# Two-layer graph attention with a mixer and experts: edges held in step order from the first stage, softmax weights kept on chip

**Profile.** One profiled execution on the slowest core, in us unless ns is written; L12 is line 12 of the kernel. 1 busy time (PEld: TensorE's weight loads), 2 busy tenths in 40 slices (PEclk: granted clock), 3 DMA queues, 4 the chain that ended last, 5 costly groups with the idle time before them and its releaser, 6 DMA issues. The chain is left out here.

```text
span 6623.6 us, 141691 instructions
## 1 busy us (share of the span) xinstructions
PE 5425.0 (82%) x34911; PEld 4315.6 (65%) x34911; DVE 3611.9 (55%) x7024; ACT 2712.1 (41%) x6976; POOL 3332.2 (50%) x3577
## 2 busy tenths in 40 slices
PE   4792888888888888885948888888888868999999
PEld 3691666666666666663836666666656637888888
DVE  5786555565555655555866666555565653222222
ACT  4000444444444444442025555555555533333333
POOL 4402666666666666662147777777777750000000
PEclk8895777777777777778979999999999978999999
DMA  6551333333333333333824333333343341000000
GB/s 210 133 181 55 92 98 95 97 98 94 99 95 96 97 96 95 95 97 82 282 71 116 114 114 115 113 114 114 114 115 114 114 121 42 6 6 5 6 6 6
DMA packets 292582, 631.35 MB, mean 95 GB/s; under 512 B 80902, under 2 KB 159505, under 8 KB 292410
## 3 DMA queue, kind: packets, MB, share of 16 engines
q0 software_dynamic: 162080, 431.46, 23.0%
q1 hardware_dynamic: 116410, 195.02, 8.8%
q10 hardware_dynamic: 14048, 4.37, 0.6%
HBM read 582.31 MB, written 48.27 MB: 95 GB/s over the span
## 5 line engine op out<-in xcount | busy, mean ns | idle before, releaser
L877 POOL DMA_INDIRECT g_row<-ztab,g_idx x1616 | 1541.4, 954 | 667.6 <-issue 478.2
L1023 PE MATMUL g_ps<-g_scaled,g_onehot 128*128 128x258 f32 x3232 | 1496.5, 557 | 350.5 <-DVE acc L1108 234.9
L877 POOL DMA_INDIRECT w_row<-ztab,w_idx x1616 | 1535.5, 950 | 486.2 <-issue 428.9
L1313 PE MATMUL w_ps<-w_scaled,w_onehot 128*128 128x257 f32 x3232 | 1122.8, 440 | 353.6 <-ACT w_scaled L1245 243.4
L1108 DVE TENSOR_TENSOR acc<-acc,g_ps 128x258 f32 x1616 | 683.3, 423 | 930.9 <-PE g_ps L1023 805.0
L1245 ACT ACTIVATE w_scaled<-w_row,ex 128x256 f32<-128x256 f32 x1616 | 812.4, 508 | 870.8 <-DMA w_row<-ztab,w_idx 867.2
L1389 DVE TENSOR_TENSOR acc<-acc,w_ps 128x257 f32 x1616 | 682.0, 422 | 763.7 <-PE w_ps L1313 687.2
L969 ACT ACTIVATE g_scaled<-g_row,ex 128x128 f32<-128x128 f32 x3232 | 984.6, 389 | 120.0 <-DMA g_row<-ztab,g_idx 94.2
L1023 PEld LDWEIGHTS g_ps<-g_scaled,g_onehot 128*128 128x128 f32 x3232 | 671.2, 256 | 507.9 <-ACT g_scaled L969 342.8
L1313 PEld LDWEIGHTS w_ps<-w_scaled,w_onehot 128*128 128x128 f32 x3232 | 528.8, 202 | 680.1 <-ACT w_scaled L1245 543.7
L1029 PEld LDWEIGHTS g_pK<-g_v,g_KF 128*128 128x128 f32 x3178 | 774.3, 270 | 198.0 <-issue 58.9
(11 more groups left out here) (408 smaller groups left out, 6625.2 us busy)
## 6 DMA issues: line engine op xcount, KB each, us to landing
l_loa<-src_lo_d SPq DMA_DIRECT2D x98, 512.0 KB
l_lob<-src_lo_d SPq DMA_DIRECT2D x98, 512.0 KB
g_row<-ztab,g_idx POOLq DMA_INDIRECT x1616
w_row<-ztab,w_idx POOLq DMA_INDIRECT x1616
xtab<-acc SPq DMA_DIRECT2D x1, 6400.0 KB, 27.3
ztab<-zs SPq DMA_DIRECT2D x50, 128.0 KB, 1.7
g_x<-xtab SPq DMA_DIRECT2D x50, 128.0 KB
ztab<-z_zs SPq DMA_DIRECT2D x50, 128.0 KB
```

Of the source, the lines that this page charges most:

```text
L877: pool.indirect_dma_start(G[n][:, :], None, ztab, bass.IndirectOffsetOnAxis(ap=idx[:, slot, first + n:first + n + 1], axis=0)).then_inc(s_ ...
L1023: pe.matmul(ps[n % NB][:, :], OH[:, m, :], GS[:, m, :], start=True, stop=True).then_inc(s_mm, 1)
L1313: pe.matmul(ps[n % NB][:, :], OH[:, m, :], GS[:, m, :], start=True, stop=True).then_inc(s_mm, 1)
```

**Timings so far.**

| what | us |
| --- | --- |
| time before, median of 3 runs | 6619.33 |
| lowest to highest | 6614.94 to 6633.13 |
| the profiled execution | 6625.46 |
| its span | 6623.6 |

**Computes.**

```python
def gat_layer(x, W, a_l, a_r, b, src, dst, num_nodes):   # layer 1: 2 heads of 128; layer 2: 1 head of 256
    z = (x @ W).reshape(num_nodes, heads, d)
    el = jnp.einsum('nhd,hd->nh', z, a_l)
    er = jnp.einsum('nhd,hd->nh', z, a_r)
    e = el[src] + er[dst]
    e = jnp.where(e > 0, e, 0.2 * e)
    m = jax.ops.segment_max(e, dst, num_segments=num_nodes)
    ex = jnp.exp(e - m[dst])
    s = jax.ops.segment_sum(ex, dst, num_segments=num_nodes)
    alpha = ex / s[dst]
    out = jax.ops.segment_sum(z[src] * alpha[:, :, None], dst, num_segments=num_nodes)
    return out + b[None, :, :]

xn = layernorm(x)
x = x + gnn(xn, src, dst) + mix(xn)      # gnn: gat_layer, relu, gat_layer; mix: higher-order linear attention
return x + ffn(layernorm(x))             # ffn: 8 experts, weighted by a softmax
```

**Change tried.** The tiles of `src` and `dst` are fetched in step order early in the first stage, straight into whole rows (step = 13 x partition + column), and `src_of`, `dst_of`, the scan marks and the index rows for the one-hot matmuls are made from them; the 26 transposes of this run on PE in the middle of the projection. The softmax thus works on 1612 steps in place of 1563 tiles, which makes 101 units of 16 in place of 98 in each layer. Its weights are transposed from the row layout into `T["ex"]` by PE and ACT, one head while DVE scans the next, with no store and no fetch. Transposes ahead of the scans go four to a PSUM bank with one copy for four. Two rows of ones in `far` are loaded by DMA, not set by DVE.

```diff
@@ -34,7 +34,7 @@
...
+UNITS = (STEPS + UA - 1) // UA
 SLOTS = 4
...
@@ -254,20 +256,17 @@
                 pool.wait_ge(s_io, 5)
 
                 pool.wait_ge(s_tiles, 1)
-                pool.wait_ge(s_dw, 5 * 16)
+                pool.wait_ge(s_dw, 2 * 16)
+                for j in range(JT):
+                    off = bass.IndirectOffsetOnAxis(ap=T["tile_of"][:, j:j + 1], axis=0)
+                    for name, rows_of in (("dst", dst_rows), ("src", src_rows)):
+                        pool.indirect_dma_start(rows_of[:, j * P:j * P + P], None, D[name].rearrange("(t e) -> t e", e=P), off).then_inc(s_ge, 16)
                 for k in range(NT):
                     g = k // NG
                     if k % NG == 0 and g >= 2:
                         pool.wait_ge(s_u, g - 1)
                     pool.indirect_dma_start(GR[g % 2][:, k % NG, :], None, D["dst"].rearrange("(t e) -> t e", e=P),
                                             bass.IndirectOffsetOnAxis(ap=T["row_tile"][:, k:k + 1], axis=0)).then_inc(s_gr[g % 2], 16)
-                for j in range(JT):
-                    if j >= NE:
-                        pool.wait_ge(s_m, j - NE + 1)
-                    off = bass.IndirectOffsetOnAxis(ap=T["tile_of"][:, j:j + 1], axis=0)
-                    for a, name in enumerate(("src", "dst")):
-                        pool.indirect_dma_start(GE[j % NE][:, a, :], None, D[name].rearrange("(t e) -> t e", e=P),
-                                                off).then_inc(s_ge[j % NE], 16)
 
             @block.sync
             def _(sp):
@@ -286,9 +285,12 @@
...
                 for a, b in ((D["src"], sf), (D["dst"], df)):
                     sp.dma_start(a.rearrange("(p c) -> p c", c=COLS), b[:, :]).then_inc(s_dw, 16)
-                sp.dma_start(D["window"][1:1 + P * COLS].rearrange("(p c) -> p c", c=COLS), df[:, :]).then_inc(s_dw, 16)
-                sp.dma_start(D["window"][0:1].rearrange("(a c) -> a c", a=1), ends[:, 0:1]).then_inc(s_dw, 16)
-                sp.dma_start(D["window"][1 + P * COLS:2 + P * COLS].rearrange("(a c) -> a c", a=1), ends[:, 1:2]).then_inc(s_dw, 16)
+                sp.wait_ge(s_zero, 1)
+                sp.dma_start(D["er1"].rearrange("(p c) h -> p (c h)", c=COLS), zero[:, :]).then_inc(s_ez, 16)
+                for h in range(2):
+                    half = D["er2"][h * P * COLS // 2:(h + 1) * P * COLS // 2, :]
+                    sp.dma_start(half.rearrange("(p c) h -> p (c h)", c=COLS // 2), zero[:, :]).then_inc(s_ez, 16)
+                sp.dma_start(D["ones"].rearrange("(p c) -> p c", p=P), ones_b[:, 0:SLOTS * UA]).then_inc(s_dz, 16)
...
-                sp.dma_start(dx[:, :], bass.AP(w.tensor, 0, [[COLS, P], [1, COLS + 2]])).then_inc(s_b, 16)
...
+                sp.wait_ge(s_tiles, 1)
+                sp.dma_start(D["block_of"].rearrange("(p c) -> p c", c=JT), brow_i[:, :]).then_inc(s_wb, 16)
+                sp.wait_ge(s_wb, 16)
+                sp.dma_start(T["block_of"][:, :], D["block_of"].rearrange("(a c) -> a c", a=1)).then_inc(s_wb, 16)
...
@@ -395,22 +395,39 @@
...
                 norms(0, K)
-                ch.link(dve.tensor_scalar(wi[:, :], si[:, :], P - 1, None, ALU.bitwise_and))
                 shifts(1, 0, K)
...
+                dve.wait_ge(s_ge, 2 * JT * 16)
+                ch.inc(dve.tensor_tensor(local.rearrange("p (j e) -> p j e", e=P), dst_rows.rearrange("p (j e) -> p j e", e=P),
+                                         bcast(T["first_node"][:, :], P), ALU.subtract))
+                ch.link(dve.tensor_copy(wi[:, :], src_rows[:, :]))
+                dve.sem_inc(s_l, 1)
+                ch.inc(dve.tensor_scalar(di[:, :], wi[:, :], P - 1, None, ALU.bitwise_and))
+                ch.link(dve.tensor_scalar(wi[:, :], wi[:, :], 7, None, ALU.arith_shift_right))
+                ch.inc(dve.tensor_copy(wb[:, 0, :], di[:, :]))
+                ch.link(dve.tensor_copy(hi[:, :], wi[:, :]))
                 shifts(2, K, NT)
+                ch.link(dve.tensor_scalar(hi[:, :], hi[:, :], float(MID), None, ALU.subtract))
+                ch.inc(dve.tensor_copy(wb[:, 1, :], hi[:, :]))
+                ch.link(dve.scalar_tensor_tensor(out=wb[:, 2, :], in0=hi[:, :], scalar=1.0, in1=hi[:, :], op0=ALU.add, op1=ALU.mult))
+                dve.sem_inc(s_kz, 1)
+                ch.inc(dve.tensor_scalar(T["first_dst"][:, :], dst_rows[:, 0:1], float(N - 1), None, ALU.min))
+                for k in range(JS):
+                    a, b = 2 * k, min(2 * k + 2, JT)
+                    dve.wait_ge(s_m, k + 1)
+                    for part, to in enumerate((T["src_of"], T["dst_of"])):
+                        dve.tensor_copy(to[:, :].rearrange("p (r j) -> p j r", j=JT)[:, a:b, :], pp[k % 2][:, 0:b - a, part, :]).then_inc(s_r, 1)
+                dve.wait_ge(s_b, 32)
+                dve.wait_ge(s_ez, 48)
+                ch.inc(dve.tensor_tensor(T["same"][:, :], dx[:, 0:COLS], dx[:, 1:1 + COLS], ALU.is_equal))
+                ch.link(dve.tensor_tensor(T["starts"][:, :], dx[:, 0:COLS], dx[:, 1:1 + COLS], ALU.not_equal))
+                ch.link(dve.tensor_scalar(T["starts"][:, :], T["starts"][:, :], -BIG, None, ALU.mult))
+                ch.link(dve.tensor_reduce(T["chain"][:, 0:1], T["starts"][:, :], AX_X, ALU.add))
 
...
@@ -429,27 +446,14 @@
...
+                ch.link(dve.tensor_tensor(pos[:, :], pos[:, :], block0[:, :], ALU.add))
                 ch.link(dve.tensor_tensor(pos[:, :], pos[:, :], equal[:, :], ALU.add))
...
-                ch.inc(dve.tensor_tensor(T["same"][:, :], dx[:, 0:COLS], dx[:, 1:1 + COLS], ALU.is_equal))
-                for a, b, c in ((T["starts"], 0, 1), (T["ends"], 2, 1)):
-                    ch.link(dve.tensor_tensor(a[:, :], dx[:, b:b + COLS], dx[:, c:c + COLS], ALU.not_equal))
-                    ch.link(dve.tensor_scalar(a[:, :], a[:, :], -BIG, None, ALU.mult))
-                for a, n in ((T["starts"], 0), (T["ends"], 1)):
-                    ch.link(dve.tensor_reduce(T["chain"][:, n:n + 1], a[:, :], AX_X, ALU.add))
-                dve.wait_ge(s_bt, 1)
-                ch.link(dve.tensor_copy(brow_i[:, :], pt[0:JT, :]))
-                dve.sem_inc(s_br, 1)
-                for j in range(JT):
-                    dve.wait_ge(s_ge[j % NE], 32 * (j // NE + 1))
-                    dve.tensor_scalar(GE[j % NE][:, 1, :], GE[j % NE][:, 1, :], T["first_node"][:, j:j + 1], None,
-                                      ALU.subtract).then_inc(s_l, 1)
-                    dve.wait_ge(s_m, j + 1)
-                    dve.tensor_copy(T["src_of"][:, j * P:j * P + P], pp[:, 0, :]).then_inc(s_r, 1)
-                    dve.tensor_copy(T["dst_of"][:, j * P:j * P + P], pp[:, 1, :]).then_inc(s_r, 1)
-                dve.wait_ge(s_r, 2 * JT)
+                ch.link(dve.tensor_tensor(T["ends"][:, :], dx[:, 2:2 + COLS], dx[:, 1:1 + COLS], ALU.not_equal))
+                ch.link(dve.tensor_scalar(T["ends"][:, :], T["ends"][:, :], -BIG, None, ALU.mult))
+                ch.link(dve.tensor_reduce(T["chain"][:, 1:2], T["ends"][:, :], AX_X, ALU.add))
...
@@ -479,24 +485,26 @@
...
+                def pairs(first, last_):
+                    with pe.Fori(first, last_) as i:
+                        for u in range(2):
+                            turn(i * 2 + (u + 1), 1 - u)
+                            project(i * 2 + u, u)
+
                 turn(0, 0)
-                with pe.Fori(0, PAIRS - 1) as i:
-                    for u in range(2):
-                        turn(i * 2 + (u + 1), 1 - u)
-                        project(i * 2 + u, u)
+                pairs(0, K)
+                for k in range(JS):
+                    pe.wait_ge(s_l, 1)
+                    if k >= 2:
+                        pe.wait_ge(s_r, 2 * k - 2)
+                    for j in range(2 * k, min(2 * k + 2, JT)):
+                        for a, rows_of in enumerate((src_rows, local)):
+                            mm = pe.transpose(pp[k % 2][:, j % 2, a, :], rows_of[:, j * P:j * P + P], ident[:, :])
+                    mm.then_inc(s_m, 1)
+                pairs(K, PAIRS - 1)
                 turn(NT - 1, 1)
                 project(NT - 2, 0)
                 project(NT - 1, 1)
-
-                pe.wait_ge(s_tiles, 1)
-                pe.transpose(pt[0:JT, :], bf[:, :], ident[:, :]).then_inc(s_bt, 1)
-                for j in range(JT):
-                    pe.wait_ge(s_l, j + 1)
-                    if j:
-                        pe.wait_ge(s_r, 2 * j)
-                    for a in range(2):
-                        mm = pe.transpose(pp[:, a, :], GE[j % NE][:, a, :], ident[:, :])
-                    mm.then_inc(s_m, 1)
                 pe.wait_ge(s_nw, 32)
                 for n in range(8):
...
@@ -512,6 +520,17 @@
...
+
+                def neighbours():
+                    act.wait_ge(s_ge, 2 * JT * 16)
+                    act.dma_start(dx[1:P, 0:1], dx[0:P - 1, COLS:COLS + 1]).then_inc(s_b, 16)
```

(166 more changed lines are left out.)

39 lines of the change are left out of this document (10 added, 29 removed).

**Estimate beforehand.** The change was taken to act on serial stretches between the untouched long gather stages and experts, savings coming off the end. Sum: 34 + 23 + 8 + 22 + 18 - 14 = 91 us less, 6528 us, range 6497 to 6572.

**Effect.** The edit saved 1.1% of the run time.

The changed kernel took 6545.54 us (median; 6540.57 to 6549.86) against 6619.59 us for the kernel before (four runs; the table above has the median of three of them): a ratio of 0.9885, 95% interval 0.9867 to 0.9902, 74 us less. The forecast was 91 us less.

The account below looks back on a forecast made before the run.

Parts of the forecast that it names:

- the weights no longer go through DRAM: After the last exponential: about 7 us each replaces DVE's waits and copies; 34 us less in layer 1, 23 in layer 2.
- Transposes four to a bank: PE's transposes ahead of the scans: handshakes of 11.4 us cut to a few, 5 and 3 us less.
- The memsets: Two one-row memsets cost 13.8 us in both layers; DMA of ones takes back some 3: 22 us less for both.
- The first stage: Pairwise fetch, the chain from 150 to 200 us, moved ahead; projection held up some 15 us; 18 us less.
- The extra units: Three added units of 64 matmuls in each layer, 2.9 and 1.9 us each: 14 us more.
- The long stages: The long gather stages and the experts, claimed untouched by the change.
- The way in which it could have ended slower: Projection stalls cancel what is freed and gather loops lose some 2%: about 6640 us; slower by over 0.3% 0.03.

**Why the forecast came out nearly right, and which terms were off.**

The forecast was 6528 us with a range of 6497 to 6572; measured were 6545.54 us. The direction and the place of the main gain were right. Two terms of the sum were too large and one was too small, and they make up most of the 17 us between.

**Main cause of the gain: the weights no longer go through DRAM.** The step said 34 us less in layer 1 and 23 in layer 2, as the interval from the last exponential to the first fetch of node rows was filled by a store, 13 rounds of indirect fetches, transposes and copies, with nothing else to do. Measured were 34.7 and 22.9 us less (43.5 to 8.8 us and 31.7 to 8.8 us). With the way through DRAM alone put back in the changed kernel, these intervals were 43.3 and 31.4 us again and the kernel took 6596.98 us: 51 of the 74 us are gone. The time was not in the amount of work: ACT's copies of one head now take 3.9 us, DVE's took 5.5 us for both heads. It was in the chain store, fetch, transpose, copy. In layer 1 GpSimd set its pace: it issued 26 indirect fetches (13 tiles, two heads), one every 1.25 us with no wait for data or for a buffer, 32.2 of the 43.5 us. In layer 2 it issued 13 within 20.9 us and waited 8.2 us of these for PE to free a buffer. The page "DMA: Bandwidth & Descriptors" of the Trainium skill, section "Latency and other measured facts", speaks of about 2 us as the fixed cost of a DMA, mostly the round trip to memory. The indirect fetches of tiles in the kernel before took 2.4 to 2.6 us from issue to landing, a little more; in layer 1 this time was exposed only behind the last fetch, issued at 634.7 us and transposed at 637.3.

That the terms of 34 and 23 us fit within 1 us is partly luck. The forecast took as the old interval only DVE's waits and copies, 41.4 and 29.6 us, where from the last exponential to the first fetch it was 43.5 and 31.7; and it put about 7 us in their place, where 8.8 were measured. The two errors, of about 2 us each, cancel.

**Transposes four to a bank.** Forecast were 5 and 3 us less, measured 4.2 and 2.6. The size was about right, but the row behind it was misread: of the 11.4 us that PE was idle before these transposes, called handshakes, 7.1 were one wait during DVE's two scans of `er` and 2.4 the start of the block. What counted was DVE's side in layer 1: its 12 waits of 0.36 us, 4.4 in all, became 2.2, and the rest came from 8 copies in place of 26. No run undid this part alone.

**The memsets: this step was mis-sized.** The forecast took their 13.8 us in each layer as exposed, less some 3 for the load of ones, 22 us for both. Measured were 8.2 and 6.3, 14.5 us in all. Each softmax begins with a store of 6400 node terms of 16 bytes. While it runs the DMA engines are full and move next to nothing; windows of the changed kernel in layer 2, and then of the kernel before under its two one-row memsets of layer 1 (DMA share and GB/s are the last two columns):

```profile
core 0: us, PE busy (x) PEld busy (x) DVE busy (x) ACT busy (x) POOL busy (x), PEclk, DMA share, GB/s
3058.00:3060.00 2.00, 0.00 (x0) 0.00 (x0) 1.73 (x10) 0.00 (x0) 1.69 (x2) 0.50 2.12 4
3060.00:3062.00 2.00, 0.00 (x0) 0.00 (x0) 0.73 (x4) 0.00 (x0) 1.39 (x3) 0.50 1.81 5
3062.00:3064.00 2.00, 0.00 (x0) 0.00 (x0) 0.00 (x0) 0.00 (x0) 1.69 (x2) 0.50 1.91 39
...
3070.00:3072.00 2.00, 0.00 (x0) 0.00 (x0) 0.00 (x0) 0.00 (x0) 1.55 (x2) 0.50 0.96 341
```

```profile
200.00:210.00 10.00, 0.00 (x0) 0.00 (x0) 8.24 (x2) 0.00 (x0) 7.56 (x9) 0.50 1.53 9
210.00:220.00 10.00, 0.00 (x0) 0.00 (x0) 8.24 (x2) 0.00 (x0) 7.57 (x8) 0.50 0.08 2
```

In the changed kernel the first load of source indices of layer 2 is issued at 3057.4 us and DVE gets it at 3072.8; in the kernel before it was issued after the memsets, at 3122.9, and was there at 3127.4. The memsets had covered the store. Without them DVE waits 8.7 us (layer 1) and 12.0 us (layer 2) for the index load. With the store moved into the middle of the loop, these waits fell to 1.1 and 1.2 us, and with the memsets put back to 0.45 us in layer 2. The load of ones, which was the forecast's only deduction, stood unmoved in the kernel with the store in the loop, so it is not what DVE waits for. But there the store stopped the loop of units, by 10.4 and 15.2 us: in both places tried it delayed the loads that were due. The same page, section "Issuing engines are not separate DMA queues", says that DMAs started by different engines run on the same 16 DMA engines and interleave. The trace agrees: the store is issued by ACT, and the loads that it delays by SyncE.

**The first stage: right in direction, too large by 3 us, for a reason the forecast had not seen.** The forecast was 18 us less, with 15 us of delay in the projection; measured were 15.1 less. The projection hardly suffered: ACT's last copy of this stage, which had started at 197.2 us, started at 163.7, 33.5 us earlier. What ended the stage was another chain, through DVE, whose first row comparison had moved from 93.4 to 120.2 us. DVE stood 17.3 us for PE to come to the new transposes, and the row comparisons were queued behind that wait; GpSimd stood 25.2 us for the first comparison before it could fetch further rows. With two groups of comparisons moved ahead of that wait, the first stage ended 14.7 us earlier still and the kernel took 6534.81 us (6528.84 to 6537.02). No run put the old order of the edges back, so that the 15.1 us come from the earlier fetches is read from the two traces only.

**The extra units.** Three more units in each layer were put at 8.7 and 5.6 us, by the rate of matmuls; the stretch grew by 8.3 and 8.9 us. The term for layer 2 was too small by 3 us, and not by scatter alone: the three other kernels that leave this loop as it is took 7.9 to 11.9 us more than the kernel before. In the trace of the changed kernel DVE waits 3.0 us for the last unit but one, on a gap of PE of 2.2 us for which the profile shows no releaser, in the part of the loop that is now written out for five units and not for two. No run was made on it, and the cause is open.

**The long stages.** They were taken as unchanged. From the first fetch of layer 1 to the softmax of layer 2 the changed kernel took 5.8 us more. No effect of the change is shown by that: the four kernels of the experiments, which leave this stretch alone, took 2.2 to 17.1 us less than the kernel before. From the first fetch of layer 2 to the end it took 4.5 us less, and here the traces point the other way: all five kernels with the change took 3230.0 to 3232.6 us against 3235.6, and their gather loop of layer 2 took 2025.9 to 2026.9 us from first to last fetch against 2030.9. A small gain there may belong to the change; there is one trace of the kernel before, and the cause is open.

**The way in which it could have ended slower**, a stalled projection and a gather loop slower by 2%, did not occur: the two gather loops, of 2336.6 and 2030.9 us, differed by 0.2% each, one up and one down. Its price was also put a little high: 2% of these loops are 87 us, and with the 18 us of the first stage lost that gives 6633 us, not 6640.

**What to carry to other kernels.**

A short serial stretch is worth what lies between two events on its chain, not what its busiest instruction takes; here 57.6 us came from two intervals with 5.5 and 3.8 us of DVE work in them. Where an engine issues many fetches in such a stretch, count them: 26 at 1.25 us each were 32.5 us. Before an engine's instruction is removed, look at what else runs under it: memsets that held DVE for 17.3 us in each layer, waits between them included, hid a store of small pieces, and 8.2 and 6.3 us came back. And when an early load is used in the middle of another engine's program, check what is queued in order behind the wait for it.

**What the runs showed of the hardware.**

- While a store of 6400 pieces of 16 bytes (100 KB) ran, the DMA engines were held for some 8 us at a share of 1.7 to 2.2 and 4 to 49 GB/s (changed kernel, layer 1, 188 to 196 us). A load of 512 KB that another engine issued behind it was there after 15.4 us; with the store under the memsets it took 4.5 us (both layer 2). The page "DMA: Bandwidth & Descriptors" of the Trainium skill, section "Why small descriptors are slow (HBM only)", names a fixed cost of each packet and descriptor; no run here separates it.
- ACT's copy into a strided output took twice as long. It copied 128x512 f32 from PSUM into `T["ex"]`, with 104 bytes between neighbours, in 1126 ns, and the same count from PSUM to rows without gaps in 566 ns (`w_qT` to `w_QT`, in the gather of layer 2 of the same trace).
- GpSimd issued indirect fetches of tiles one every 1.25 us: 0.95 us busy and 0.30 us to the next, with no wait, 26 times in a row. They landed 2.4 to 2.6 us after issue.
- The gather loop of layer 1, the same instructions in every kernel, took 2336.6 us before, 2340.5 after the change and 2327.0, 2334.7, 2321.3 and 2329.3 in the four experiments, from its first to its last fetch. That is a spread of 19 us, so differences under some 15 us of the whole kernel are better read from the stretches than from the total.
